# A depthwise 7x7 convolution with a squeeze-and-excite gate: who copies the PSUM banks, where the tap boxes stay, and how many buffers the rounded input has

## The chip, the core and the metric

One core of a Trainium2 chip runs the whole program. The metric is the device time of one execution in microseconds (us); lower is better. Engines are named as in the profile: PE is TensorE's matmuls and PEld its weight loads, DVE is VectorE, ACT is ScalarE, POOL is GpSimd, SP is SyncE, which issues the DMAs.

## What is computed

`x` has 16 images of 64 channels of 256 x 256 numbers (float32). The reference, cut to what matters:

```python
xm = dwconv(x, w7, b7, 3) + dwconv(x, w5, b5, 2) + dwconv(x, w3, b3, 1)   # per channel
y = mean(xm, axis=(2, 3))
y = relu(y @ fc1_w.T + fc1_b)
y = sigmoid(y @ fc2_w.T + fc2_b)
out = einsum('nchw,oc->nohw', xm * y[:, :, None, None], w1x1) + b1x1
return out + x
```

The three depthwise convolutions are added into one 7x7 kernel per channel. The gate `y` of an image needs the sums over all of that image's convolved channels, so the mix by `w1x1` of an image can only start when its convolution is finished.

## The kernel before

**Tiling.** The work runs in 256 steps t: 16 images n of 16 quads q, a quad being four channels. Step t convolves quad q of image n, and after it the step *mixes* u = t - 16, a stripe of the image before (image 0 has no mix; the last 16 mixes run by themselves as a tail). Each of the four channels of a quad has 32 partitions and one PSUM bank, c = 0 to 3.

**The convolution on PE** (`conv_slots`, matmul at L574) has 36 slots of four matmuls, one for each channel, each with its own weight load. Input and taps are split into a rounded part and a rest, so that three products make up the float32 result: slots 0 to 11 multiply the rounded input `hi` by the rounded taps `whi`, slots 12 to 23 `hi` by the rest of the taps `wlo`, slots 24 to 35 the rest of the input `lo` by `whi`. In slot 0, before the weights of bank c are loaded, PE waits until bank c of the convolution before has been copied out. In the first image the banks alternate between two PSUM tensors; from the second on the mix has the other four banks, and there is one set for the convolution.

**The mix on PE** (`mix_quad`, L592) is 32 matmuls of transposed pieces `zT` of the kept result by gated weights `w2`.

**The order on each engine is written out by hand**; every engine works its queue in order:

- VectorE, step t: `add` of u - 1 (L431, mix plus bias plus `x` into `xres`), four transposes of `Y` into `zT` (L422), `x_in(t+1)` (edges at L398, transposes of `xin` into `xT` at L405 and L413), then `evacuate_last(t)`: the copy of bank 3 with the bias into `Y` (L485) and a sum over it (L488).
- ScalarE, step t: `w_hi(t+1)` (L334), `x_hi(t+1)` (L327, the rounded copy of `xT` into one of two buffers of `hi`, after convolution t - 1), then `evacuate(t)`: the copies of banks 0, 1, 2 with bias and with the sum in the accumulator (L343), bank by bank as `conv_done` counts.
- GpSimd, step t: `w_lo(t)` (L312, after slot 23 of convolution t - 1, by `wlo_used`), `x_lo(t)` (L304, after convolution t - 1).
- SP, step t: `load_res(u)` (L233), `store_out(u-1)` (L240), a wait for `w_lo(t+1)` and the load of the tap box of quad t + 3 (L227), a wait for the transposes of `x_in(t+1)` and the load of x for t + 3 (L223). The boxes of all 16 quads are the same in every image, but they have two buffers and are loaded again in every step.

**The head of an image** (`first_step`, t = 16 n) puts the small matmuls of the gate between slots of the convolution: at slot 4 the sums (L606, after all copies, the last sum and the first half of VectorE's `add`), at slot 12 fc1 (L610), at slot 20 fc2 (L615). Two steps at a time stand in a hardware loop on PE, so an odd and an even step differ by the loop's jump.

Of the kernel before, what the change touches and what calls it, by code (L numbers as in the profile page):

```python
# [20 lines left out]
def conv_se_kernel(nc, x, w7, b7, w5, b5, w3, b3, fc1_w, fc1_b, fc2_w, fc2_b, w1x1, b1x1, out):  # L21
    f32 = mybir.dt.float32
    f32r = mybir.dt.float32r
# [9 lines left out]
    NC = 4  # L33
# [25 lines left out]
    with ctx:  # L59
# [87 lines left out]
        wlo_done = sem("wlo_done")  # L147
        wlo_used = sem("wlo_used")
        conv_done = sem("conv_done")
        evac_done = sem("evac_done")  # L150
        last_evac = sem("last_evac")
        last_sum = sem("last_sum")

# [53 lines left out]

        def box_all(par):
            return bass.AP(boxes, par * BOX, [[2 * BOX, P], [1, BOX]])

        def box_halves(par):
            return bass.AP(boxes, par * BOX, [[2 * BOX, P], [CW // 2, 2], [CW, BR], [1, CW // 2]])

# [3 lines left out]
        def _(sp):  # L217
# [8 lines left out]
            def load_box(t):  # L226
                sp.dma_start(boxes[:, t % 2], b_quads[t % NQ]).then_inc(box_loaded[t % 2], 16)  # L227

# [57 lines left out]
        @block_.gpsimd  # L286
        def _(pool):
            nc.gpsimd.memset(stage[0], 0.0).then_inc(stage_zeroed, 1)
            for ap in (ident, dup_h, dup_o, fc1T[:, :]):
                nc.gpsimd.memset(ap, 0.0).then_inc(consts_made, 1)  # L290
            nc.gpsimd.memset(ones[:, :], 1.0).then_inc(consts_made, 1)
            nc.gpsimd.memset(all1, 1.0).then_inc(consts_made, 1)
            pool.wait_ge(consts_made, 6)
            for ap, pattern in ((ident, [[-1, C]]), (dup_h, [[-32, 2], [0, 4], [-1, 32]]),
                                (dup_o, [[0, 2], [-1, C]])):
                nc.gpsimd.affine_select(out=ap, in_=ap, compare_op=ALU.not_equal, fill=1.0, base=0,
                                        pattern=pattern, channel_multiplier=1).then_inc(consts_made, 1)

            def x_lo(t):

                need(pool, conv_done, 4 * t)
                for h, (a, z) in enumerate(PARTS):
                    pool.wait_ge(hi_done, 2 * t + h + 1)
                    nc.gpsimd.tensor_tensor(lo[:, G * a:G * z, 0:KW], xT[:, G * a:G * z],  # L304
                                            hi[:, t % 2, G * a:G * z, 0:KW].bitcast(f32), ALU.subtract
                                            ).then_inc(lo_done, 1)

            def w_lo(t):
                pool.wait_ge(whi_done, 2 * t + 2)
                need(pool, wlo_used, t)  # L310
                for put, box in ((middle, box_all), (sides, box_halves)):
                    nc.gpsimd.tensor_tensor(put(wlo, TAB, 0), box(t % 2),  # L312
                                            put(whi, 2 * TAB, t % 2 * TAB).bitcast(f32),
                                            ALU.subtract).then_inc(wlo_done, 1)

            pool.wait_ge(pads_zeroed, 5)
            for t in range(NT):
                w_lo(t)
                x_lo(t)

        @block_.scalar
        def _(act):
            def x_hi(t):
                need(act, conv_done, 4 * t - 4)
                for h, (a, z) in enumerate(PARTS):
                    act.wait_ge(tin_done, 6 * t + 2 * h + 4)
                    nc.scalar.activation(hi[:, t % 2, G * a:G * z, 0:KW], xT[:, G * a:G * z], ACT.Copy  # L327
                                         ).then_inc(hi_done, 1)

            def w_hi(t):  # L330
                act.wait_ge(box_loaded[t % 2], 16 * (t // 2) + 16)
                need(act, conv_done, 4 * t - 4)
                for put, box in ((middle, box_all), (sides, box_halves)):
                    nc.scalar.activation(put(whi, 2 * TAB, t % 2 * TAB), box(t % 2), ACT.Copy).then_inc(whi_done, 1)  # L334
# [12 lines left out]
            def gates(n):  # L347
# [19 lines left out]
        def _(dve):  # L367
# [14 lines left out]
            for ap in (edges[:, :, :, :].rearrange("p a r w -> p (a r w)"),  # L382
                       hi[:, :, :, KW:SL].bitcast(f32).rearrange("p h v k -> p (h v) k"),
                       lo[:, :, KW:SL].bitcast(f32),
# [72 lines left out]
            def gate_head(n):  # L457
# [32 lines left out]

            for t in range(NT):
# [13 lines left out]
                if head:  # L505
                    weights(t // NQ)
                evacuate_last(t)

# [14 lines left out]
        def _(pe):  # L523
# [29 lines left out]

            def windows(src, c, par, r, s):
                size, off = (PER, 0) if src is lo else (2 * PER, par * PER)
                first = 2 * s * SL + (KW, 0, SL, 1)[r + 1]
                return bass.AP(src, 32 * c * size + off + first, [[size, 32], [4 * SL, JW], [1, KW]])

            def conv_slots(t, par, mix, a, b):
                for k in range(a, b):  # L560
# [8 lines left out]
                    for c in range(NC):  # L569
                        if k == 0 and c < NC - 1:  # L570
                            need(pe, evac_done, 3 * t - 2 + c if mix else 3 * t - 5 + c)
                        if k == 0 and c == NC - 1:
                            need(pe, last_evac, t if mix else t - 1)
                        last = mm(bank(c, par, mix), taps(w, c, par, r, s), windows(src, c, par, r, s),  # L574
                                  start=(k == 0), stop=(k == LAST))
# [21 lines left out]
            def first_step(n, conv):  # L597
# [3 lines left out]
                if conv:  # L601
                    conv_slots(t, 0, True, 0, 4)
                pe.wait_ge(evac_done, 3 * t)
                pe.wait_ge(last_sum, t)
                need(pe, out_done, 2 * u - 1)
                mm(ps_se[0:C, 0:1], sums[:, :], ones[:, :], start=True, stop=True).then_inc(se_sum, 1)  # L606
                if conv:
                    conv_slots(t, 0, True, 4, 12)
                pe.wait_ge(mean_done, n)
                mm(ps_se[:, 1:2], fc1T[:, :], mean[:, :], start=True, stop=True).then_inc(se_fc1, 1)  # L610
                if conv:
                    conv_slots(t, 0, True, 12, 20)
# [54 lines left out]
```

## Time and profile before

| what | value |
|---|---|
| median of 3 runs | 3053.18 us (3051.62 to 3053.67) |
| the profiled execution | 3052.08 us, of which 3050.3 us are the span of its instructions |
| busy share of the span | PE 98%, PEld 70%, DVE 78%, ACT 40%, POOL 46% |
| granted TensorE clock, mean over the span | 0.987 |
| DMA | 828.80 MB, queue q1 90.4% of the 16 engines' span |

A row of instructions reads: start (in a timeline), busy time, engine, line, operation, output <- inputs, shapes, count, and in square brackets how long the engine was idle ahead of it and which instruction ended that. A row with a count has several instructions merged.

### The profile page before, as it was taken

How to read it: one execution, taken by the hardware profiler on the slowest of the kernel's cores; microseconds unless marked ns; L12 is line 12 of the kernel's file. 1: busy time of each engine (PE TensorE's matmuls, PEld its weight loads, DVE VectorE, ACT ScalarE, POOL GpSimd, SP SyncE). 2: the span in 40 equal slices, each digit the busy share in tenths (PEclk: the TensorE clock that was granted, in tenths of full speed). 3: DMA queues.
4: the chain of work that ended last, by engine and by line, in shares of the span. 5: the costliest groups of instructions: out<-in, count | busy, mean ns of one | idle time of the engine just before them, and what ended most of it. 6: DMA issues, size and time to landing. Idle time of an engine off the chain costs nothing.

```text
span 3050.3 us, 104640 instructions
## 1 busy us (share of the span) xinstructions
PE 2988.5 (98%) x45200; PEld 2142.2 (70%) x45200; DVE 2365.7 (78%) x4186; ACT 1228.2 (40%) x2594; POOL 1412.2 (46%) x1038
## 2 busy tenths in 40 slices
PE   7999999999999999999999999999999999999986
PEld 6977777777777777777777777777777777777741
DVE  6678777787777777877777777778787787787876
ACT  3544444434434444344443443444434434444310
POOL 4554444444444444454444444544444444444420
PEclk9999999999999999999999999999999999999986
DMA  4379999999999999999999999999999999999989
GB/s 137 122 229 284 279 282 282 276 285 278 280 282 282 281 278 283 275 286 280 278 285 275 284 284 276 284 276 283 280 281 283 275 285 280 280 282 279 285 233 320
DMA packets 156655, 828.80 MB, mean 272 GB/s; under 512 B 25408, under 2 KB 58176, under 8 KB 58176
## 3 DMA queue, kind: packets, MB, share of 16 engines
q1 hardware_dynamic: 156544, 827.73, 90.4%
q14 instruction: 91, 0.75, 0.1%
q8 instruction: 20, 0.33, 0.0%
HBM read 557.88 MB, written 269.75 MB: 271 GB/s over the span
## 4 chain that ended last, share of the span: by engine, by line
PE 95%; DMA 3%; SPq 1%; ACT 0%; DVE 0%; issue 0%; DVEq 0%; ACTq 0%
PE ps_conv L574 78%; PE ps_mix L592 15%; PE ps_mix L574 2%; DMA out_dram<-xres 1%; DMA out_dram<-xin 1%; DMA xin<-in_x_dram 0%; SPq L233 0%; DMA box_scratch<-Y 0%; DMA xres<-in_x_dram 0%; DVE xres L431 0%; SPq L249 0%; PE ps_mix L610 0%; SPq L240 0%; ACT Y L343 0%; PE ps_mix L606 0%; PE ps_mix L615 0%
## 5 line engine op out<-in xcount | busy, mean ns | idle before, releaser
L304 POOL TENSOR_TENSOR lo<-xT,hi 128x1088 fp32r<-128x1088 f32 (+1 forms) x512 | 1146.7, 2264 | 490.8 <-PE ps_conv L574 475.4
L327 ACT ACTIVATE hi<-xT 128x1088 fp32r<-128x1088 f32 (+1 forms) x512 | 542.8, 1091 | 1426.0 <-DVE xT L413 1426.0
L574 PE MATMUL ps_conv<-hi,whi 32*128 32x512 f32 x11904 | 893.7, 422 | 6.8 <-ACT hi L327 5.7
L574 PEld LDWEIGHTS ps_conv<-hi,whi 32*128 32x128 f32 x11904 | 639.7, 186 | 328.6 <-ACT Y L343 199.8
L574 PE MATMUL ps_conv<-hi,wlo 32*128 32x512 f32 x11904 | 855.1, 411 | 0.0
L574 PE MATMUL ps_conv<-lo,whi 32*128 32x512 f32 x11904 | 841.6, 407 | 0.0
L574 PEld LDWEIGHTS ps_conv<-lo,whi 32*128 32x128 f32 x11904 | 677.5, 186 | 112.6
L574 PEld LDWEIGHTS ps_conv<-hi,wlo 32*128 32x128 f32 x11904 | 662.7, 186 | 124.2
L312 POOL TENSOR_TENSOR wlo<-boxes,whi 128x160 fp32r<-128x160 f32 x512 | 261.4, 534 | 1022.4 <-PE ps_conv L574 992.6
L431 DVE SCALAR_TENSOR_TENSOR xres<-ps_mix,ob,xres 128x1024 f32<-128x1024 f32 x496 | 614.0, 1280 | 126.3 <-PE ps_mix L592 113.8
L405 DVE STREAM_TRANSPOSE xT<-xin 128x512 f32<-128x512 f32 (+1 forms) x1024 | 638.2, 661 | 0.0
L422 DVE STREAM_TRANSPOSE zT<-Y 128x512 f32<-128x512 f32 x992 | 616.9, 678 | 0.0
L343 ACT ACTIVATE Y<-ps_conv,cbias 128x512 f32<-128x512 f32 x744 | 524.0, 729 | 159.1 <-PE ps_conv L574 159.1
L485 DVE TENSOR_SCALAR Y<-ps_conv,cbias 128x512 f32<-128x512 f32 x248 | 186.4, 751 | 468.3 <-PE ps_conv L574 468.3
L592 PE MATMUL ps_mix<-zT,w 32*64 32x512 f32 x7936 | 507.7, 610 | 15.1 <-DVE xres L431 8.2
L592 PEld LDWEIGHTS ps_mix<-zT,w 32*64 32x64 f32 x7936 | 149.9, 132 | 256.0 <-issue 223.1
L488 DVE TENSOR_REDUCE sums<-Y 128x1 f32<-128x512 f32 x256 | 175.7, 686 | 8.8
L343 ACT ACTIVATION_READ_ACCUMULATOR Y<-ps_conv,cbias 128x1 f32 x744 | 147.6, 198 | 0.0
L334 ACT ACTIVATE whi<-boxes 128x160 fp32r<-128x160 f32 x512 | 145.2, 341 | 0.0
L398 DVE COPY edges<-xin 128x40 f32<-128x40 f32 (+1 forms) x512 | 89.4, 218 | 21.1 <-POOL lo L304 15.0
L413 DVE STREAM_TRANSPOSE xT<-edges 128x64 f32<-128x64 f32 x512 | 84.0, 202 | 0.0
L592 PE MATMUL ps_mix<-xT,w 32*64 32x512 f32 x256 | 38.1, 1045 | 14.8 <-DVE xres L431 7.7
(66 smaller groups left out, 309.8 us busy)
## 6 DMA issues: line engine op xcount, KB each, us to landing
xin<-in_x_dram SPq DMA_DIRECT2D x256, 1024.0 KB, 5.5
xres<-in_x_dram SPq DMA_DIRECT2D x496, 512.0 KB, 7.7
out_dram<-xres SPq DMA_DIRECT2D x496, 512.0 KB, 6.0
boxes<-box_scratch SPq DMA_DIRECT2D x256, 80.0 KB, 2.0
xin<-in_x_dram SPq DMA_DIRECT2D x16, 512.0 KB, 9.1
out_dram<-xin SPq DMA_DIRECT2D x16, 512.0 KB, 9.9
box_scratch<-Y SPq DMA_DIRECT2D x1, 1280.0 KB, 8.1
Y<-in_L_conv_b_dram SPq DMA_DIRECT2D x3, 0.2 KB
```

What stands on the lines that cost most here:

```text
L304: nc.gpsimd.tensor_tensor(lo[:, G * a:G * z, 0:KW], xT[:, G * a:G * z], hi[:, t % 2, G * a:G * z, 0:KW].bitcast(f32), ALU.subtract).then_i ...
L312: nc.gpsimd.tensor_tensor(put(wlo, TAB, 0), box(t % 2), put(whi, 2 * TAB, t % 2 * TAB).bitcast(f32), ALU.subtract).then_inc(wlo_done, 1)
L327: nc.scalar.activation(hi[:, t % 2, G * a:G * z, 0:KW], xT[:, G * a:G * z], ACT.Copy).then_inc(hi_done, 1)
L334: nc.scalar.activation(put(whi, 2 * TAB, t % 2 * TAB), box(t % 2), ACT.Copy).then_inc(whi_done, 1)
L343: nc.scalar.activation(kept(ch, n % 2), bank(c, q % 2, n > 0).rearrange("p (j k) -> p k j", k=KW), ACT.Identity, bias=cbias[:, ch:ch + 1], ...
L405: nc.vector.transpose(dst, src).then_inc(tin_done, 1)
L422: nc.vector.transpose(dst, src).then_inc(tz_done, 1)
L431: nc.vector.scalar_tensor_tensor(out=part, in0=ps_mix[:, 2 * i:2 * i + 2].rearrange("p t e -> p (t e)"), scalar=ob1[:, 0:1], in1=part, op0 ...
L485: nc.vector.tensor_scalar(kept(ch, n % 2), src, cbias[:, ch:ch + 1], None, ALU.add).then_inc(last_evac, 1)
L488: nc.vector.reduce_sum(sums[:, ch:ch + 1], kept(ch, n % 2), axis=mybir.AxisListType.XY).then_inc(last_sum, 1)
L574: last = mm(bank(c, par, mix), taps(w, c, par, r, s), windows(src, c, par, r, s), start=(k == 0), stop=(k == LAST))
L592: last = mm(ps_mix[C * b:C * b + C, r], w2[32 * r:32 * r + 32, h], z_part(alt, b, h)[32 * r:32 * r + 32], start=(h == 0), stop=(h == 1))
```

## The change

VectorE copies banks 2 and 3, ScalarE banks 0 and 1; the sums over what VectorE copied are made by ScalarE, in a pass over `Y` in SBUF with the accumulator, and VectorE's own sum goes. `boxes` has room for all 16 quads, so each box is loaded once, in the first image. `hi` has one buffer: `x_hi(t)` waits until slot 23 of the convolution before has read it (`hi_used`, which takes the place of `wlo_used`). In the head of an image the small matmuls move from slots 4, 12, 20 to 6, 14, 22.

```diff
-        hi = sb("hi", [P, 2, U * G, SL], f32r)
+        hi = sb("hi", [P, U * G, SL], f32r)
-        boxes = sb("boxes", [P, 2, BOX])
+        boxes = sb("boxes", [P, NQ, BOX])
...
                 if t + 3 < NT:
-                    sp.wait_ge(wlo_done, 2 * t + 4)
-                    load_box(t + 3)
+                    if t + 3 < NQ:
+                        sp.wait_ge(wlo_done, 2 * t + 4)
+                        load_box(t + 3)
                     sp.wait_ge(tin_done, 6 * t + 12)
                     load_x(t + 3)
...
             def w_lo(t):
                 pool.wait_ge(whi_done, 2 * t + 2)
-                need(pool, wlo_used, t)
+                need(pool, hi_used, t)
...
             def x_hi(t):
-                need(act, conv_done, 4 * t - 4)
+                need(act, hi_used, t)
...
-                for c in range(NC - 1):
+                for c in range(2):
                     ch = NC * q + c
                     act.wait_ge(conv_done, 4 * t + c + 1)
                     nc.scalar.activation(kept(ch, n % 2), bank(c, q % 2, n > 0).rearrange("p (j k) -> p k j", k=KW),
                                          ACT.Identity, bias=cbias[:, ch:ch + 1], accum_out=sums[:, ch:ch + 1]
                                          ).then_inc(evac_done, 1)
+                for c in range(2, NC):
+                    ch = NC * q + c
+                    act.wait_ge(vec_evac, 2 * t + c - 1)
+                    nc.scalar.activation(kept(ch, n % 2), kept(ch, n % 2), ACT.Copy, accum_out=sums[:, ch:ch + 1]
+                                         ).then_inc(sum_done, 1)
...
-            def evacuate_last(t):
-                n, ch = t // NQ, NC * (t % NQ) + NC - 1
-                dve.wait_ge(conv_done, 4 * t + 4)
+            def evacuate_two(t):
+                n = t // NQ
                 if n:
                     dve.wait_ge(tz_done, 4 * (t - NQ) + 4)
-                src = bank(NC - 1, t % 2, n > 0).rearrange("p (j k) -> p k j", k=KW)
-                nc.vector.tensor_scalar(kept(ch, n % 2), src, cbias[:, ch:ch + 1], None, ALU.add
-                                        ).then_inc(last_evac, 1)
-                dve.wait_ge(last_evac, t + 1)
-                nc.vector.reduce_sum(sums[:, ch:ch + 1], kept(ch, n % 2), axis=mybir.AxisListType.XY
-                                     ).then_inc(last_sum, 1)
+                for c in range(2, NC):
+                    ch = NC * (t % NQ) + c
+                    dve.wait_ge(conv_done, 4 * t + c + 1)
+                    src = bank(c, t % 2, n > 0).rearrange("p (j k) -> p k j", k=KW)
+                    nc.vector.tensor_scalar(kept(ch, n % 2), src, cbias[:, ch:ch + 1], None, ALU.add
+                                            ).then_inc(vec_evac, 1)
...
-                        if k == 0 and c < NC - 1:
-                            need(pe, evac_done, 3 * t - 2 + c if mix else 3 * t - 5 + c)
-                        if k == 0 and c == NC - 1:
-                            need(pe, last_evac, t if mix else t - 1)
+                        if k == 0 and c < 2:
+                            need(pe, evac_done, 2 * t - 1 + c if mix else 2 * t - 3 + c)
+                        if k == 0 and c >= 2:
+                            need(pe, vec_evac, 2 * t - 3 + c if mix else 2 * t - 5 + c)
...
                     if k == 23:
-                        last.then_inc(wlo_used, 1)
+                        last.then_inc(hi_used, 1)
...
                 if conv:
-                    conv_slots(t, 0, True, 0, 4)
-                pe.wait_ge(evac_done, 3 * t)
-                pe.wait_ge(last_sum, t)
+                    conv_slots(t, 0, True, 0, 6)
+                pe.wait_ge(evac_done, 2 * t)
+                pe.wait_ge(sum_done, 2 * t)
                 need(pe, out_done, 2 * u - 1)
```

## Rows read from the trace of the kernel before

**Rows 1.** The page's first part: busy us (share of the span) x instructions.
```profile
PE 2988.5 (98%) x45200; PEld 2142.2 (70%) x45200; DVE 2365.7 (78%) x4186; ACT 1228.2 (40%) x2594; POOL 1412.2 (46%) x1038
```

**Rows 2.** The page's chain that ended last: shares of the span by line.
```profile
PE ps_conv L574 78%; PE ps_mix L592 15%; PE ps_mix L574 2%; DMA out_dram<-xres 1%; DMA out_dram<-xin 1%; DMA xin<-in_x_dram 0%; SPq L233 0%; DMA box_scratch<-Y 0%; DMA xres<-in_x_dram 0%; DVE xres L431 0%; SPq L249 0%; PE ps_mix L610 0%; SP
```

**Rows 3.** Timeline of ScalarE and VectorE, 1506.5 to 1509 us.
```profile
1506.63 0.74 ACT L343 ACTIVATE Y<-ps_conv,cbias 128x512 f32<-128x512 f32 x1 [0.63 <-PE ps_conv L574]
...
1508.03 0.74 ACT L343 ACTIVATE Y<-ps_conv,cbias 128x512 f32<-128x512 f32 x1
1508.63 0.22 ACT L343 ACTIVATION_READ_ACCUMULATOR Y<-ps_conv,cbias 128x1 f32 x1
...
1506.83 0.75 DVE L485 TENSOR_SCALAR Y<-ps_conv,cbias 128x512 f32<-128x512 f32 x1 [1.93 <-PE ps_conv L574]
1507.62 0.69 DVE L488 TENSOR_REDUCE sums<-Y 128x1 f32<-128x512 f32 x1
```

**Rows 4.** Timeline, PE's weight loads in short windows from 1508.4, and of 12 slots.
```profile
1508.59 0.18 PEld L574 LDWEIGHTS ps_conv<-hi,whi 32*128 32x128 f32 x2 [0.81 <-ACT Y L343]
...
1508.90 0.19 PEld L574 LDWEIGHTS ps_conv<-hi,whi 32*128 32x128 f32 x4
...
1508.59 3.10 PEld L574 LDWEIGHTS ps_conv<-hi,whi 32*128 32x128 f32 x48 [0.81 <-ACT Y L343]
```

**Rows 5.** Timeline, weight loads behind a small matmul of a head, 357.3 to 357.4.
```profile
357.33 0.19 PEld L574 LDWEIGHTS ps_conv<-hi,whi 32*128 32x128 f32 x4
```

**Rows 6.** Timeline, weight loads in short windows: two steps and the next starts.
```profile
368.38 0.18 PEld L574 LDWEIGHTS ps_conv<-hi,whi 32*128 32x128 f32 x2 [0.81 <-ACT Y L343]
...
368.90 0.19 PEld L574 LDWEIGHTS ps_conv<-hi,whi 32*128 32x128 f32 x4 [0.33 <-ACT Y L343]
...
380.09 0.18 PEld L574 LDWEIGHTS ps_conv<-hi,whi 32*128 32x128 f32 x2 [0.81 <-ACT Y L343]
...
391.46 0.18 PEld L574 LDWEIGHTS ps_conv<-hi,whi 32*128 32x128 f32 x2 [0.81 <-ACT Y L343]
...
391.76 0.30 PEld L574 LDWEIGHTS ps_conv<-hi,whi 32*128 32x128 f32 x8
...
402.96 0.18 PEld L574 LDWEIGHTS ps_conv<-hi,whi 32*128 32x128 f32 x2 [0.81 <-ACT Y L343]
```

**Rows 7.** Timeline, weight loads of the first and last such start of 238.
```profile
184.51 0.18 PEld L574 LDWEIGHTS ps_conv<-hi,whi 32*128 32x128 f32 x2 [0.81 <-issue]
...
184.98 0.30 PEld L574 LDWEIGHTS ps_conv<-hi,whi 32*128 32x128 f32 x8 [0.29 <-ACT Y L343]
...
2923.49 0.18 PEld L574 LDWEIGHTS ps_conv<-hi,whi 32*128 32x128 f32 x2 [0.81 <-ACT Y L343]
...
2923.76 0.19 PEld L574 LDWEIGHTS ps_conv<-hi,whi 32*128 32x128 f32 x4
```

**Rows 8.** Timeline around slot 23 of one convolution, GpSimd and ScalarE.
```profile
1515.30 1.03 POOL L312 TENSOR_TENSOR wlo<-boxes,whi 128x160 fp32r<-128x160 f32 x2 [3.94 <-PE ps_conv L574]
1515.36 2.12 ACT L327 ACTIVATE hi<-xT 128x1088 fp32r<-128x1088 f32 x2 [6.06 <-DVE xT L413]
```

**Rows 9.** Timeline, weight loads in the head of an image, 354 to 381.
```profile
355.61 1.04 PEld L574 LDWEIGHTS ps_conv<-hi,whi 32*128 32x128 f32 x16 [0.81 <-ACT Y L343]
...
357.13 0.19 PEld L606 LDWEIGHTS ps_mix<-ones,sums 128*64 128x64 f32 x2 [0.48 <-DVE xres L431]
...
359.53 0.30 PEld L610 LDWEIGHTS ps_mix<-mean,fc1T 64*128 64x128 f32 x2 [0.40 <-issue]
```

**Rows 10.** Timeline in the first image: ScalarE's hi and the next convolution.
```profile
103.87 2.12 ACT L327 ACTIVATE hi<-xT 128x1088 fp32r<-128x1088 f32 x2 [3.79 <-DVE xT L413]
...
106.12 3.09 PEld L574 LDWEIGHTS ps_mix<-hi,whi 32*128 32x128 f32 x48
```

**Rows 11.** Stretches, middle and tail: us, busy (x) by engine, PEclk, DMA, GB/s.
```profile
1500.00:1650.00 150.00, 150.00 (x2306) 107.33 (x2298) 118.00 (x210) 61.76 (x128) 71.51 (x52) 1.00 0.94 282
2960.00:3050.00 90.00, 57.57 (x408) 14.30 (x392) 60.06 (x73) 0.00 (x0) 0.00 (x0) 0.65 0.98 319
```

More of the change, by code:

```diff
@@ L147, in conv_se_kernel @@
         wlo_done = sem("wlo_done")
-        wlo_used = sem("wlo_used")
+        hi_used = sem("hi_used")
         conv_done = sem("conv_done")
         evac_done = sem("evac_done")
-        last_evac = sem("last_evac")
-        last_sum = sem("last_sum")
+        vec_evac = sem("vec_evac")
+        sum_done = sem("sum_done")
         tz_done = sem("tz_done")
@@ L206, in sides, with box_all, box_halves @@
             return bass.AP(tab, off + 5 * CW + CW // 2, [[size, P], [SUB - CW // 2, 2], [CW, BR], [1, CW // 2]])
[L208 to L212, printed above, removed]
+        def box_all(q):
+            return bass.AP(boxes, q * BOX, [[NQ * BOX, P], [1, BOX]])
+        def box_halves(q):
+            return bass.AP(boxes, q * BOX, [[NQ * BOX, P], [CW // 2, 2], [CW, BR], [1, CW // 2]])
         block_ = ctx.enter_context(nc.Block())
@@ L226, in load_box @@
             def load_box(t):
-                sp.dma_start(boxes[:, t % 2], b_quads[t % NQ]).then_inc(box_loaded[t % 2], 16)
+                sp.dma_start(boxes[:, t], b_quads[t]).then_inc(box_loaded[t % 2], 16)
             def load_res(u):
@@ L309, in w_lo @@
                 pool.wait_ge(whi_done, 2 * t + 2)
-                need(pool, wlo_used, t)
+                need(pool, hi_used, t)
                 for put, box in ((middle, box_all), (sides, box_halves)):
-                    nc.gpsimd.tensor_tensor(put(wlo, TAB, 0), box(t % 2),
+                    nc.gpsimd.tensor_tensor(put(wlo, TAB, 0), box(t % NQ),
                                             put(whi, 2 * TAB, t % 2 * TAB).bitcast(f32),
@@ L323, in x_hi @@
             def x_hi(t):
-                need(act, conv_done, 4 * t - 4)
+                need(act, hi_used, t)
                 for h, (a, z) in enumerate(PARTS):
                     act.wait_ge(tin_done, 6 * t + 2 * h + 4)
-                    nc.scalar.activation(hi[:, t % 2, G * a:G * z, 0:KW], xT[:, G * a:G * z], ACT.Copy
+                    nc.scalar.activation(hi[:, G * a:G * z, 0:KW], xT[:, G * a:G * z], ACT.Copy
                                          ).then_inc(hi_done, 1)
             def w_hi(t):
-                act.wait_ge(box_loaded[t % 2], 16 * (t // 2) + 16)
+                if t < NQ:
+                    act.wait_ge(box_loaded[t % 2], 16 * (t // 2) + 16)
                 need(act, conv_done, 4 * t - 4)
                 for put, box in ((middle, box_all), (sides, box_halves)):
-                    nc.scalar.activation(put(whi, 2 * TAB, t % 2 * TAB), box(t % 2), ACT.Copy).then_inc(whi_done, 1)
+                    nc.scalar.activation(put(whi, 2 * TAB, t % 2 * TAB), box(t % NQ), ACT.Copy).then_inc(whi_done, 1)
             def evacuate(t):
@@ L382, in _ @@
             for ap in (edges[:, :, :, :].rearrange("p a r w -> p (a r w)"),
[L383 removed]
+                       hi[:, :, KW:SL].bitcast(f32),
                        lo[:, :, KW:SL].bitcast(f32),
@@ L461, in gate_head @@
                 nc.vector.tensor_scalar(mean[:, :], ps_se[0:C, 0:1], 1.0 / HW, None, ALU.mult).then_inc(mean_done, 1)
-                dve.wait_ge(evac_done, 3 * NQ * n)
-                dve.wait_ge(last_evac, NQ * n)
+                dve.wait_ge(evac_done, 2 * NQ * n)
+                dve.wait_ge(vec_evac, 2 * NQ * n)
                 z_in(u, 0, 0, None)
@@ L506, in _ @@
                     weights(t // NQ)
-                evacuate_last(t)
+                evacuate_two(t)
             first = NT - NQ
@@ L552, in taps, with windows @@
                 return tab[:, a:a + P]
-            def windows(src, c, par, r, s):
-                size, off = (PER, 0) if src is lo else (2 * PER, par * PER)
+            def windows(src, c, r, s):
                 first = 2 * s * SL + (KW, 0, SL, 1)[r + 1]
-                return bass.AP(src, 32 * c * size + off + first, [[size, 32], [4 * SL, JW], [1, KW]])
+                return bass.AP(src, 32 * c * PER + first, [[PER, 32], [4 * SL, JW], [1, KW]])
             def conv_slots(t, par, mix, a, b):
@@ L569, in conv_slots @@
                     for c in range(NC):
-                        if k == 0 and c < NC - 1:
-                            need(pe, evac_done, 3 * t - 2 + c if mix else 3 * t - 5 + c)
-                        if k == 0 and c == NC - 1:
-                            need(pe, last_evac, t if mix else t - 1)
-                        last = mm(bank(c, par, mix), taps(w, c, par, r, s), windows(src, c, par, r, s),
+                        if k == 0 and c < 2:
+                            need(pe, evac_done, 2 * t - 1 + c if mix else 2 * t - 3 + c)
+                        if k == 0 and c >= 2:
+                            need(pe, vec_evac, 2 * t - 3 + c if mix else 2 * t - 5 + c)
+                        last = mm(bank(c, par, mix), taps(w, c, par, r, s), windows(src, c, r, s),
                                   start=(k == 0), stop=(k == LAST))
@@ L607, in first_step @@
                 if conv:
-                    conv_slots(t, 0, True, 4, 12)
+                    conv_slots(t, 0, True, 6, 14)
                 pe.wait_ge(mean_done, n)
@@ L611, in first_step @@
                 if conv:
-                    conv_slots(t, 0, True, 12, 20)
+                    conv_slots(t, 0, True, 14, 22)
                 pe.wait_ge(hid_done, n)
@@ L616, in first_step @@
                 if conv:
-                    conv_slots(t, 0, True, 20, 36)
+                    conv_slots(t, 0, True, 22, 36)
                 pe.wait_ge(w2_done, 2 * n)
```

2 lines of the change are left out of this document (1 added, 1 removed).

## The prediction

> **What bounds the kernel now.** I read the busy shares first. TensorE (PE) is busy for 98% of the span [rows 1], and the chain that ended last is the convolution's matmuls at L574 for 78% and the mix matmuls at L592 for 15% [rows 2]. Where PE is the chain, a gain must come out of the time between its own instructions, so I went on to one ordinary step (convolution t, then the mix of u = t - 16) in order of time. ScalarE starts on the banks of a finished convolution at 1506.63, its third copy starts at 1508.03, and the accumulator read behind it ends at 1508.63 + 0.22 = 1508.85; VectorE starts its one bank at 1506.83 [rows 3]. PE's weight loads show who needs this: the next convolution loads weights for banks 0 and 1 at 1508.59, but for bank 2 only at 1508.90, 0.05 us after ScalarE's third bank [rows 4]. PE takes its instructions in order, so bank 3 and every later load stand behind bank 2. This lag is the item on which the forecast rests.
>
> The PE row does not show it as idle time, since matmuls already issued still count as busy. The Trainium skill (Perfetto Trace Analysis, Identifying the Most-Contended Engine) says that matmul busy share is a bad measure because matmuls are pipelined, and that weight loads tell more. The trace agrees with the page: the lag stands in the load rows alone. By the PE row, all there is to win is 2% or 62 us [rows 1]; by the loads there are some 70 us in the middle.
>
> **What the lag costs.** Where nothing holds PE, after the small matmuls of a head step, the first four loads start together: x4 in 0.19 us, each about 0.18 long, so the third lags by about 0.01 [rows 5]. Here it lags by 0.31. Does that reach the end of the step? I compare two steps at the same place in the loop: one with a lag of 368.90 - 368.38 = 0.52 lasts 380.09 - 368.38 = 11.71, one with 391.76 - 391.46 = 0.30 lasts 402.96 - 391.46 = 11.50 [rows 6]. Lag 0.22 more, step 0.21 more: it is passed on whole. It occurs at 238 starts of a convolution that follow a mix, from the one at 184.51 (lag 0.47) to the one at 2923.49 (0.27) [rows 7]: 220 of 0.24 to 0.31 and 18 of 0.47 to 0.58, mostly the step after a head. The sum is 69.6 us; less 0.01 for each, 67.
>
> **The change part by part.**
> Bank 2 to VectorE. ScalarE's second copy is over about when its third starts now, 1508.03, and with the accumulator read about 0.1 later, 0.45 before the natural start at 1508.59. VectorE starts at 1506.83 and a copy takes 0.75 [rows 3]; two end by 1508.33, 0.26 before. So no bank is late, and the 67 us go. What is late next is PE's own change from mix to convolution, the 0.81 before 1508.59. That row names ScalarE, but bank 0 was copied by 1507.37 and bank 1 by 1508.14, so I leave it in place.
> VectorE's own load: minus a sum of 0.69, plus a copy of 0.75, so 0.06 x 256 = 15 us of work. It was idle for 1.93 us before its copy [rows 3] and then has to wait for the mix anyway: nothing.
> ScalarE's sums. It loses one copy with accumulator (about 0.95) and gets two passes over SBUF with accumulator. No row shows these; the two copies of hi, 1088 and 1024 elements out of SBUF, take 2.12 together [rows 8], and one of 512 out of PSUM 0.74, so with 0.22 for the accumulator each is between 0.7 (half a copy of hi) and 1.3. I take 0.95, by the PSUM copy of the same size. ScalarE then works 0.95 longer in a step where it waits 6.06 before hi [rows 8]: nothing. Without that cover up to 0.95 x 240 = 228 us. The Trainium skill (ScalarE: Activation LUTs, Step-by-step) says that ScalarE is closer to PSUM and VectorE closer to SBUF, so this change hands each the dearer side. By the table of the Trainium skill (VectorE: DVE Perf Modes, The TRN2 errata) such a pass takes (224 + 512) / 1.2 = 613 ns, an estimate that no run here shows yet; the sum would still be 2985.
> Head steps (15, every 16th step). The matmul of sums moves from slot 4 to slot 6 and waits for ScalarE's sums. Before, its weight loads at 357.13 come after 0.48 idle, for VectorE's addition; the next small matmul's come after 0.40 with no wait [rows 9]. So 0.08 x 15 = 1 us is gained. Two slots later, at about 0.25 each (48 loads, 12 slots, in 3.10 [rows 4]), and without lag it stands at about 357.3. The second copy ends 0.45 before the convolution's start at 355.61 [rows 9], and two sums of 0.95 end at 357.1; of 1.3, at 357.8, which loses 0.5 x 15 = 7 us. I take the gain of 1.
> One buffer for hi. The copy x_hi(t+1) now waits for slot 23 of convolution t, and behind it on ScalarE stand the bank copies. GpSimd's w_lo already waits for that slot and starts at 1515.30; x_hi starts at 1515.36, released by VectorE's transposes [rows 8]. So the new wait ends no later than the old one, and without the lag slot 23 comes 0.3 earlier still. In the first image, which has no mix, x_hi ends at 103.87 + 2.12 = 105.99 and the next convolution starts at 106.12 [rows 10]: a margin of 0.13, so 0 to 0.1 on 15 steps. I take 0 and keep 2 us.
> Box loads. 240 of 256 go, 80 KB of 3152 KB in a step, 2.5%. On SP's queue one issue and the wait for w_lo ahead of the x load go with each; the x load still waits for the transposes, which end at about the same time. DMA is busy 0.94 in the middle at 282 GB/s; in the tail it moves 319 GB/s [rows 11]. A step of 11.50 [rows 6] becomes 11.21. If all the 0.94 had to remain, it would need 11.50 x 0.94 x 0.975 = 10.5 us; if 0.94 is as full as it gets, 11.50 x 0.975 = 11.21, just the new step. So DMA does not stop the gain, but there is little behind it; 0.02 x 239 = 5 us are kept for the range. Nothing counted.
> The sum: the profiled execution took 3052.1 (span 3050.3 and 1.8 around it). 3052.1 - 67 - 1 = 2984. The median of the runs is 1.1 higher, so **2985 us**, 2.2% faster.
>
> **The rivals.**
> Copies late on VectorE (partial gain). Bank 3 now comes second on VectorE, with 0.26 to spare. If VectorE reaches its copies later than now or they slow each other, each 0.1 beyond that costs 0.1 x 238 = 24 us; half the gain gives 3019. For it: the margin is small and VectorE is in order. Against: it sits idle 1.93 just before.
> No change. If PE makes up the lag, or DMA at 0.94 is full and slower than by bytes, the time stays at 3052. For it: PE 98% busy [rows 1], DMA 0.94. Against: the pair of steps [rows 6].
> Slower: hi with one buffer. If x_hi is released only near the end of convolution t, the two copies on ScalarE come behind 2.12 us of it. ScalarE idles 0.63 before its copies [rows 3], so 0.3 without the lag, and has 0.45 behind them: a delay of 0.75 is free, and over 0.75 + 0.28 = 1.03 the kernel becomes slower than before. A release at the convolution's end would put the copies 2.12 us late: (2.12 - 0.75) x 239 = 327 us on top of 2985, so 3312. Against: w_lo sees slot 23 at 1515.30 [rows 8].
> More gain. If the 0.81 [rows 4] were a wait for ScalarE, 0.81 x 238 = 193 more, 2792. Against: banks 0 and 1 are free well before.
>
> **How the numbers follow.** Forecast 0.80, partial 0.09, no change 0.05, slower 0.04, more 0.02. The forecast's own range is 2974 (steps shrink a little more than the lag) to 2995 (sums in the heads 7, or DMA 5, and hi 2). The range reaches a little into the partial case: 2972 to 3005. A measurement of this kernel can tell about 0.2% from no change. Faster by over that: 0.91; within: 0.05; slower: 0.04.
>
> **What would show it.** Right: the third weight load starts within 0.02 of the first at every step; steps of about 11.05 and 11.2 in turn; VectorE's two copies end before the first load; ScalarE's wait ahead of hi is still VectorE's transposes, some 5 us; DMA no longer has the 240 loads. Wrong: loads for bank 3 released by VectorE's copy; ScalarE waiting for PE ahead of hi; a wait for DMA in the middle; the sums ending after slot 6.

## The result, and the profile after

The kernel after takes **2966.0 us** (median of 4, 2964.2 to 2967.4) where the kernel before takes 3052.4 beside it: ratio 0.9717, 95% interval 0.97 to 0.9734. Forecast were 2985 us and a range of 2972 to 3005. The sign and the main mechanism were right; the time lies 6 us under the range, and the kernel gained 86 us where 68 were worked out. The profiled execution took 2965.3 us (span 2963.5).

The page's first part, after (beside [rows 1]):

```profile
PE 2905.0 (98%) x45200; PEld 2057.9 (69%) x45200; DVE 2359.3 (80%) x4186; ACT 1388.2 (47%) x3106; POOL 1413.6 (48%) x1038
```

PE is as busy as before, at 98%: this row tells nothing of 86 us. The weight loads do. The timeline of PE's loads over two ordinary steps after:

```profile
1510.51 2.79 PEld L581 LDWEIGHTS ps_conv<-hi,whi 32*128 32x128 f32 x48 [0.81 <-ACT Y L346]
1513.35 2.93 PEld L581 LDWEIGHTS ps_conv<-hi,wlo 32*128 32x128 f32 x48
1516.34 2.94 PEld L581 LDWEIGHTS ps_conv<-lo,whi 32*128 32x128 f32 x48
...
1521.58 2.80 PEld L581 LDWEIGHTS ps_conv<-hi,whi 32*128 32x128 f32 x48 [0.81 <-ACT Y L346]
1524.42 2.94 PEld L581 LDWEIGHTS ps_conv<-hi,wlo 32*128 32x128 f32 x48
1527.41 2.95 PEld L581 LDWEIGHTS ps_conv<-lo,whi 32*128 32x128 f32 x48
```

And the same view before, in an even step (its first loads are at 1508.59 [rows 4]) and the odd one behind it:

```profile
1511.51 3.16 PEld L574 LDWEIGHTS ps_conv<-hi,wlo 32*128 32x128 f32 x48
1514.50 3.17 PEld L574 LDWEIGHTS ps_conv<-lo,whi 32*128 32x128 f32 x48
...
1522.90 0.20 PEld L574 LDWEIGHTS ps_conv<-hi,wlo 32*128 32x128 f32 x2
...
1525.96 0.20 PEld L574 LDWEIGHTS ps_conv<-lo,whi 32*128 32x128 f32 x2
```

Two things went. The 48 loads of a part take 2.8 to 2.95 where they took 3.10 to 3.17, because the loads of banks 2 and 3 had stayed about a slot behind those of banks 0 and 1 all along; in a short window at a start all four first loads now come together:

```profile
1521.58 0.19 PEld L581 LDWEIGHTS ps_conv<-hi,whi 32*128 32x128 f32 x4 [0.81 <-ACT Y L346]
```

The lag of the third load, 69.6 us summed over 238 starts before, is 1.6 after. That was forecast. The other was not: before, the part `hi` x `wlo` lasts 1514.50 - 1511.51 = 2.99 in the even step and 1525.96 - 1522.90 = 3.06 in the odd one, although nothing waits in either. After, it is 2.99 in both. Around 1320 us even steps lasted 11.32 to 11.34 and odd ones 11.43 to 11.46; they last 11.075 and 11.085 after. Less the lag at each start, the mean ordinary even step from t = 18 on took 11.07 before and after, the odd one 11.19 before and 11.08 after: some 0.115 less. So what the description of the kernel before puts down to the loop's jump (an odd and an even step differ) was not that: PE's matmuls and the loop are as before, and all but 0.01 of the difference is gone.

Where the 86.8 us of the span come from, by the first loads of t = 17 and t = 255 ([rows 7]; after, in short windows):

```profile
182.46 0.19 PEld L581 LDWEIGHTS ps_conv<-hi,whi 32*128 32x128 f32 x4 [0.81 <-issue]
...
2838.54 2.80 PEld L581 LDWEIGHTS ps_conv<-hi,whi 32*128 32x128 f32 x48 [0.81 <-ACT Y L346]
```

| stretch | before | after | gain |
|---|---|---|---|
| up to t = 17 | 184.51 | 182.46 | 2.05 |
| the 238 steps from t = 17 to 255 | 2738.98 | 2656.08 | 82.9 |
| the rest (last step, tail) | 126.81 | 124.96 | 1.85 |

Of the 82.9, 68.0 are the lag, and 119 odd steps by 0.115 are 13.7; 14 heads make up most of the last 1. In the first stretch 8 odd steps by the same 0.115 would be 0.9, an estimate (the run with the banks alone, below, reaches t = 17 at 183.31, 0.84 later than the kernel after). Some 2.5 us at the two ends were not followed further.

ScalarE, GpSimd and VectorE do what was forecast. The timeline of ScalarE and VectorE after, in the step before 1510.51:

```profile
1506.19 2.12 ACT L329 ACTIVATE hi<-xT 128x1088 fp32r<-128x1088 f32 x2 [5.21 <-DVE xT L422]
1508.75 0.74 ACT L346 ACTIVATE Y<-ps_conv,cbias 128x512 f32<-128x512 f32 x1 [0.44 <-PE ps_conv L581]
...
1510.15 0.67 ACT L353 ACTIVATE Y<-Y 128x512 f32<-128x512 f32 x1
...
1510.81 0.68 ACT L353 ACTIVATE Y<-Y 128x512 f32<-128x512 f32 x1
...
1511.46 0.56 ACT L337 ACTIVATE whi<-boxes 128x160 fp32r<-128x160 f32 x2
...
1508.83 1.41 DVE L496 TENSOR_SCALAR Y<-ps_conv,cbias 128x512 f32<-128x512 f32 x2 [1.61 <-PE ps_conv L581]
```

VectorE's two copies end at 1508.83 + 1.41 = 1510.24, 0.27 before the loads. ScalarE's sums come 0.66 apart and end after PE has started, and the wait ahead of `hi` is 5.21 where it was 6.06 [rows 8]. By the page it is still VectorE's transposes that `hi` waits for, in 1226.4 of 1234.0 us (the rest is one wait for PE, in the first image):

```profile
L329 ACT ACTIVATE hi<-xT 128x1088 fp32r<-128x1088 f32 (+1 forms) x512 | 543.0, 1092 | 1234.0 <-DVE xT L422 1226.4
```

### The profile page after: what moved, and what is told of

It reads as the page before. It is cut to its first block, busy times and chain, and to the rows that moved or that the text cites. A ratio compares the mean times of both kernels' runs of the same rounds, so it can differ in the third digit from the quotient of the medians.

```text
span 2963.5 us, 104414 instructions
## 1 busy us (share of the span) xinstructions
PE 2905.0 (98%) x45200; PEld 2057.9 (69%) x45200; DVE 2359.3 (80%) x4186; ACT 1388.2 (47%) x3106; POOL 1413.6 (48%) x1038
## 4 chain that ended last, share of the span: by engine, by line
PE 95%; DMA 3%; SPq 1%; DVE 0%; ACT 0%; issue 0%; DVEq 0%; ACTq 0%
PE ps_conv L581 77%; PE ps_mix L599 15%; PE ps_mix L581 2%; DMA out_dram<-xres 1%; DMA out_dram<-xin 1%; DMA xin<-in_x_dram 0%; DMA box_scratch<-Y 0%; SPq L233 0%; DMA xres<-in_x_dram 0%; DVE xres L440 0%; SPq L249 0%; PE ps_mix L617 0%; SPq L240 0%; PE ps_mix L622 0%; PE ps_mix L613 0%
## 5 line engine op out<-in xcount | busy, mean ns | idle before, releaser
L329 ACT ACTIVATE hi<-xT 128x1088 fp32r<-128x1088 f32 (+1 forms) x512 | 543.0, 1092 | 1234.0 <-DVE xT L422 1226.4
L581 PE MATMUL ps_conv<-hi,whi 32*128 32x512 f32 x11904 | 816.7, 418 | 6.8 <-ACT hi L329 5.7
L581 PEld LDWEIGHTS ps_conv<-hi,whi 32*128 32x128 f32 x11904 | 587.6, 186 | 308.4 <-ACT Y L346 193.5
L581 PE MATMUL ps_conv<-hi,wlo 32*128 32x512 f32 x11904 | 796.0, 408 | 0.0
L581 PEld LDWEIGHTS ps_conv<-lo,whi 32*128 32x128 f32 x11904 | 620.7, 186 | 124.8
L581 PEld LDWEIGHTS ps_conv<-hi,wlo 32*128 32x128 f32 x11904 | 611.4, 186 | 128.2
L496 DVE TENSOR_SCALAR Y<-ps_conv,cbias 128x512 f32<-128x512 f32 x496 | 349.8, 747 | 403.6 <-PE ps_conv L581 403.6
L346 ACT ACTIVATE Y<-ps_conv,cbias 128x512 f32<-128x512 f32 x496 | 353.9, 729 | 117.4 <-PE ps_conv L581 117.4
L353 ACT ACTIVATE Y<-Y 128x512 f32<-128x512 f32 x512 | 342.3, 681 | 0.0
L353 ACT ACTIVATION_READ_ACCUMULATOR Y<-Y 128x1 f32 x512 | 102.3, 200 | 0.0
L346 ACT ACTIVATION_READ_ACCUMULATOR Y<-ps_conv,cbias 128x1 f32 x496 | 94.6, 191 | 0.0
```

Source lines behind the costliest of these rows:

```text
L329: nc.scalar.activation(hi[:, G * a:G * z, 0:KW], xT[:, G * a:G * z], ACT.Copy).then_inc(hi_done, 1)
L353: nc.scalar.activation(kept(ch, n % 2), kept(ch, n % 2), ACT.Copy, accum_out=sums[:, ch:ch + 1]).then_inc(sum_done, 1)
```

## The experiments

The theory: 70 us of the gain are the lag, and some 17 are the place of `hi` in SBUF. A row of `hi` or `lo` has 33 numbers, 132 bytes, and `hi` begins at a multiple of 32 bytes, by the sizes of the tensors ahead of it; its second buffer, used in odd steps, lies 66 x 132 = 8712 bytes on, 8 more than a multiple of 16. A slot (r, s) reads 16 rows of 32 numbers, every fourth row, from an offset of 264 s bytes plus 0 for r = 0, 132 for r = 1, 128 for r = -1 and 4 for r = 2. So with the first buffer 4 of 12 slots begin on a multiple of 16 bytes, with the second 2. The rival: the loop, the second set of boxes and its DMAs, or the wait for `conv_done` make the odd steps longer.

**The banks alone.** The kernel after, with the two buffers of `hi` (and `conv_done` ahead of it) and the two buffers of boxes put back:

```diff
-        hi = sb("hi", [P, U * G, SL], f32r)
+        hi = sb("hi", [P, 2, U * G, SL], f32r)
-        boxes = sb("boxes", [P, NQ, BOX])
+        boxes = sb("boxes", [P, 2, BOX])
-                need(act, hi_used, t)
+                need(act, conv_done, 4 * t - 4)
```

> The changed kernel with the old two buffers of hi and the old two buffers of the boxes, loaded again in every step: of the change only the split of the bank copies and the moved slots of the heads are left. Theory A (two causes: the lag of the third bank, 68 us, and a second buffer of hi, which the odd steps read more slowly by 0.12 us each): about 2981 us, 15 above the changed kernel; the lag is gone at every step, and odd steps take 11.20 against 11.08 of even ones. Theory B (all of the gain is from the banks, the lag is worth 1.2 times its size): 2966, odd and even steps alike. Theory C (the last 15 us come from DMA, by the box loads): 2981 too, but with odd and even steps alike and all slower by 0.06.

2980.2 us, ratio 0.9771 (0.9758 to 0.9785) to 3050.9: 70.7 us, the lag's share. (The ratio, here and below, is to the kernel before measured beside each run, with its 95% interval.) PE's loads in an odd step and the next start:

```profile
1507.06 2.85 PEld L580 LDWEIGHTS ps_conv<-hi,whi 32*128 32x128 f32 x48 [0.81 <-ACT Y L344]
1509.98 3.00 PEld L580 LDWEIGHTS ps_conv<-hi,wlo 32*128 32x128 f32 x48
1513.04 2.91 PEld L580 LDWEIGHTS ps_conv<-lo,whi 32*128 32x128 f32 x48
...
1518.26 0.53 PEld L580 LDWEIGHTS ps_conv<-hi,whi 32*128 32x128 f32 x12 [0.81 <-ACT Y L344]
```

The lag is gone, and the odd step still lasts 11.20 with 3.06 for `hi` x `wlo`; the even one 11.075.

**One buffer of hi alone**, in the kernel before: `hi` has one buffer and `x_hi` waits for slot 23; nothing else.

```diff
-        hi = sb("hi", [P, 2, U * G, SL], f32r)
+        hi = sb("hi", [P, U * G, SL], f32r)
-                need(act, conv_done, 4 * t - 4)
+                need(act, hi_used, t)
```

> The kernel before, only with one buffer of hi (and its copy waiting for slot 23 of the convolution before); the banks are copied as before and the boxes loaded as before. Theory A (the lag and the second buffer's start address are two separate costs): the lag stays, all steps take 11.36 or so, about 3037. The rival that the single buffer makes ScalarE late: over 3052, with ScalarE waiting for PE ahead of hi. That only both together gain: 3052.

3037.4 us, 0.9946 (0.9932 to 0.9959): 17.1 us faster by itself than the 3054.5 beside it. 70.7 and 17.1 make 87.8; together the change gave 86.4. Between the two profiled executions it is less, 3050.3 - 3036.1 = 14.2 of span. The group of `hi` on ScalarE (busy us, mean ns, idle before):

```profile
L327 ACT ACTIVATE hi<-xT 128x1088 fp32r<-128x1088 f32 (+1 forms) x512 | 542.8, 1092 | 1429.0 <-DVE xT L413 1320.7 <-PE ps_conv L574 108.3
```

In 33 cases (108.3 us) the copy does wait for PE: three times in the first image, then once in each head and once in the step behind it. Slot 23 comes early enough all the same: the copy starts at least 4.7 us ahead of the next convolution there (2.3 to 2.5 in the first image) and takes 2.12. Odd and even ordinary steps are alike, 11.07 less the lag.

**Two buffers with the same remainder by 16**, in the kernel before: the second buffer 72 rows on instead of 66 (9504 bytes, a multiple of 16), with all waits as they were.

```diff
+    HR = 72
-        hi = sb("hi", [P, 2, U * G, SL], f32r)
+        hi = sb("hi", [P, 2, HR, SL], f32r)
-                size, off = (PER, 0) if src is lo else (2 * PER, par * PER)
+                size, off = (PER, 0) if src is lo else (2 * HR * SL, par * HR * SL)
```

> The kernel before, only with the second buffer of hi 72 rows of 33 numbers (9504 bytes, a multiple of 32) behind the first instead of 66 rows (8712 bytes, 8 more than a multiple of 32). Theory A, in the form that the start address of the second buffer is what slows the odd steps: they fall from 11.47 to about 11.34, the lag of the third bank stays at about 0.28, and the time falls by 14 to 16 us to about 3037. Theory B, C, and A in the form that two buffers as such cost it: no change, 3052.

3039.1 us, 0.9968 (0.9956 to 0.9981): 11.8 us faster without one buffer less and without any wait moved. By the medians that is less than the 17.1 of one buffer; in the traces the 238 steps from t = 17 take 2725.7 here, 2724.5 with one buffer and 2739.0 before, so most of the gain is there. The odd step's `hi` x `wlo` part, and the even step's behind it:

```profile
1493.16 3.15 PEld L575 LDWEIGHTS ps_conv<-hi,wlo 32*128 32x128 f32 x48
1496.15 3.16 PEld L575 LDWEIGHTS ps_conv<-lo,whi 32*128 32x128 f32 x48
...
1504.52 3.17 PEld L575 LDWEIGHTS ps_conv<-hi,wlo 32*128 32x128 f32 x48
1507.52 3.17 PEld L575 LDWEIGHTS ps_conv<-lo,whi 32*128 32x128 f32 x48
```

2.99 in the odd step, where it was 3.06 before, and 3.00 in the even one. It is the place of the second buffer, not the number of buffers.

**The one buffer 8, 16 and 4 bytes on**, in the kernel after:

```diff
+    OFF = 2
+    HB = U * G * SL + OFF
-        hi = sb("hi", [P, U * G, SL], f32r)
+        hi = sb("hi", [P, HB], f32r)
...
+                size, off = (PER, 0) if src is lo else (HB, OFF)
```

> The changed kernel, only with its one buffer of hi starting 8 bytes further on. Theory A, in the form of the start address: every step takes about 0.12 more in the 24 slots that read hi, 0.12 x 256 = 30 us, about 2996. Two buffers as such, theory B and C: no change, 2966.

> The kernel after with the base of hi 16 bytes on (base +8 gave 2997 us, the base as it is 2966 us). Theory A (what counts is the start of a slot's moving rows modulo 16 bytes): the same slots are fast as in the kernel after, each hi phase stays at 2.99 us, steps at 11.08 us, time 2966 us. Theory B (what counts is a larger line, 32 bytes): other slots become fast and slow, hi phases move away from 2.99 us, and the time lies some 10 to 30 us off 2966 us, most likely near the 2997 us of base +8.

> The kernel after with the base of hi 4 bytes on. Theory A (start modulo 16 bytes): with +4 the rows of r = -1 start at 132, r = 0 at 4, r = 1 at 136 and r = 2 at 8 bytes modulo 16 for even s, none of them 0, and for s = 1 they move by 264, which is 8 more than a multiple of 16, so r = 1 and r = 2 become the fast ones at s = 1 only: 2 of 12, as with +8; both hi phases 3.06 us, steps 11.20 us, time 2997 us. Rival B (start modulo 8 bytes is enough, or only the base of the whole tile counts): something else, 2966 us or above 3010 us.

By 8 bytes: 2997.0 us, 0.9824 (0.981 to 0.9837), all steps 11.20. By 16: 2962.4, 0.9709 (0.9693 to 0.9725), steps 11.067. By 4: 3007.2, 0.9853 (0.9837 to 0.987), steps 11.24: two fast slots, as told, but 10 us beyond the time expected. The parts after the shift by 8, and by 4:

```profile
1504.15 2.85 PEld L587 LDWEIGHTS ps_conv<-hi,whi 32*128 32x128 f32 x48 [0.81 <-ACT Y L351]
1507.07 3.01 PEld L587 LDWEIGHTS ps_conv<-hi,wlo 32*128 32x128 f32 x48
1510.13 2.92 PEld L587 LDWEIGHTS ps_conv<-lo,whi 32*128 32x128 f32 x48
```

```profile
1510.19 2.87 PEld L587 LDWEIGHTS ps_conv<-hi,whi 32*128 32x128 f32 x48 [0.81 <-ACT Y L351]
1513.11 3.04 PEld L587 LDWEIGHTS ps_conv<-hi,wlo 32*128 32x128 f32 x48
1516.19 2.95 PEld L587 LDWEIGHTS ps_conv<-lo,whi 32*128 32x128 f32 x48
```

**Slot by slot.** I take the loads to run one slot ahead, so that the time from the loads of slot k + 1 to those of slot k + 2 goes with the rows that slot k reads; the table below bears this out, since the times sort by those rows. The kernel after, in windows of about 0.02 us at slots 2 to 5 of one convolution:

```profile
1510.85 0.19 PEld L581 LDWEIGHTS ps_conv<-hi,whi 32*128 32x128 f32 x4
1511.11 0.20 PEld L581 LDWEIGHTS ps_conv<-hi,whi 32*128 32x128 f32 x3
1511.35 0.18 PEld L581 LDWEIGHTS ps_conv<-hi,whi 32*128 32x128 f32 x1
1511.60 0.20 PEld L581 LDWEIGHTS ps_conv<-hi,whi 32*128 32x128 f32 x3
```

0.26, 0.24, 0.25 belong to slots 1, 2, 3, whose rows begin 8, 0 and 4 bytes behind a multiple of 16. The mean over some 210 ordinary steps (the median of each slot's four loads), by that remainder:

| kernel (bytes in a row, bytes between moving rows) | 0 | 4 | 8 | 12 |
|---|---|---|---|---|
| after (132, 528) | 237 ns | 253 | 264 | 254 |
| after, `hi` 8 bytes on | 237 | 253 | 264 | 255 |
| after, 16 on | 237 | 252 | 263 | 251 |
| after, 4 on | 238 | 254 | 267 | 254 |
| rows of 37 numbers (148, 592) | 237 | 254 | 259 | 254 |
| rows of 36 numbers (144, 576) | 241 | 247 | none | 249 |
| rows of 40 numbers (160, 640) | 232 | 267 | none | 268 |
| rows of 44 numbers (176, 704) | 236 | 255 | none | 254 |

Which slots are fast moves with the shift, and 16 bytes bring the old pattern back. Twelve slots with 4, 6 and 2 of the first row's prices make 4 x 237 + 6 x 254 + 2 x 264 = 3000 ns, with 2, 6 and 4 of them 3054: 0.054 in each of the two parts that read `hi`, 0.11 of the 0.115 that an odd step lost. Of the 0.04 by which the shift by 4 makes a step longer than the shift by 8, its slots at 8 (267 in place of 264, four in each of two parts) are 0.024; the rest was not followed.

The Trainium skill (Advanced Engine Details and Errata, Memory Cachelines) says that SBUF has lines of 16 bytes and that it needs at least two hits on a line to absorb the latency. The trace agrees as to the 16 bytes: a run of 128 bytes touches 8 lines from a multiple of 16 and 9 from elsewhere, and only the former is fast. By two hits, however, 4 and 12 (a line with one number at one end) would be dearer than 8 (two at both ends); the table has it the other way round.

**Other rows.** If only the beginning counted, longer rows in `hi` and `lo` should make more slots fast: rows of 36, 40 or 44 numbers let r = 0 and r = 1 begin on a multiple of 16, half of all slots; rows of 37 leave a third.

```diff
-    SL = KW + 1
+    SL = 36
-                first = 2 * s * SL + (KW, 0, SL, 1)[r + 1]
+                first = 2 * s * SL + (SL - 1, 0, SL, 1)[r + 1]
```

> The changed kernel, only with rows of 36 numbers (144 bytes) in hi and lo instead of 33, so that the windows of the slots with row offset 0 start at multiples of 32 bytes and those with row offset 1 at multiples of 16. If a start at a multiple of 16 is what makes a slot faster: 18 of 36 slots fast instead of 12, 30 ns each, 6 x 0.03 x 256 = 46 us less, about 2920. If only a multiple of 32 counts (half of the windows of today's fast slots): 9 slots twice as fast as now and the others slow, 26 us less, 2940. If the start address is not it: 2966.

> The changed kernel, only with rows of 40 numbers (160 bytes) in hi and lo: the windows of both row offsets 0 and 1 start at multiples of 32 bytes. If 16 is what counts: as with rows of 36, about 2920. If 32 counts: 18 slots at about 220 ns, 0.4 us less in each step, about 2860, if DMA (0.94 busy) lets the step go down to 10.7. If the start address is not it: 2966.

> The kernel after with rows of 37 numbers in hi and lo (148 bytes, so that a moving window takes every fourth row, 592 bytes apart, where it is 528 now, 576 with rows of 36 and 640 with rows of 40). The starts that are multiples of 16 bytes are as many as now, 4 of 12 slots. Theory A (only the start counts): 2966 us, steps 11.08 us, fast slots 237 ns and the others 254 ns. Theory B (the distance of the rows prices the slots that do not start on such a multiple: 254 ns at 528, 248 at 576, 265 at 640 bytes): the slow slots lie at another price, and at 250 to 262 ns the time is 2950 to 2990 us; a price off the line through 248 and 265 would say that it is not the distance alone.

> The kernel after with rows of 44 numbers (176 bytes, moving rows 704 bytes apart) and, for room, the tap boxes in two buffers again (worth nothing in the run that undid them alone). Half of the 36 slots start on a multiple of 16 bytes, as with rows of 36 and 40. Slots measured so far, aligned and at 4 or 12 bytes beyond: 237 and 254 ns with moving rows 528 or 592 bytes apart, 241 and 248 at 576, 231 and 267 at 640. Theory A (what counts of the distance is its largest power of two: 16 for 528 and 592, 64 for 576 and 704, 128 for 640): 241 and 248 ns, steps of 10.91 us, 2930 us. Rival B (the distance itself, the prices drifting apart above 576): 231 and 267 ns or further apart, steps of 11.09 us or more, 2970 us or more. Rival C (neither): 237 and 254 ns, 2945 us.

Rows of 36: **2930.0 us, 0.9597 (0.9584 to 0.961)**, faster than both kernels, with steps of 10.913. Rows of 40: 2972.3, 0.973 (0.9717 to 0.9744), a miss by 50 us. Rows of 37: 2962.2, 0.9705 (0.9689 to 0.9721). Rows of 44 (boxes in two buffers): 2934.6, 0.9612 (0.9596 to 0.9628). PE's loads with rows of 36, then 40:

```profile
1502.34 2.74 PEld L581 LDWEIGHTS ps_conv<-hi,whi 32*128 32x128 f32 x48 [0.81 <-ACT Y L346]
1505.13 2.88 PEld L581 LDWEIGHTS ps_conv<-hi,wlo 32*128 32x128 f32 x48
1508.07 2.89 PEld L581 LDWEIGHTS ps_conv<-lo,whi 32*128 32x128 f32 x48
```

```profile
1503.74 2.76 PEld L581 LDWEIGHTS ps_conv<-hi,whi 32*128 32x128 f32 x48 [0.81 <-ACT Y L346]
1506.58 2.92 PEld L581 LDWEIGHTS ps_conv<-hi,wlo 32*128 32x128 f32 x48
1509.57 2.92 PEld L581 LDWEIGHTS ps_conv<-lo,whi 32*128 32x128 f32 x48
```

A part takes 2.94 at 36 and 2.99 at 40. The beginning is the rule in all of them, but its price depends on how far apart the rows lie: 528, 592 and 704 bytes are alike, 576 narrows the gap to 7 ns, 640 widens it to 36. Neither the distance nor its power of two orders these (576 and 704 share a 64 and differ), so of the last run's three theories the third holds by its slots (its time was put 10 us too high). A multiple of 32 bytes is worth no more than one of 16: with rows of 36 the slots of r = 0 begin on a multiple of 32 and those of r = 1 16 beyond one, and both take 241 to 242 ns. The shift by 16 could not tell these apart, since rows 528 bytes apart fall on both kinds in turn. What 576 and 640 do to the price stays open.

**The boxes put back**, in the kernel after: two buffers, loaded in every step.

```diff
-        boxes = sb("boxes", [P, NQ, BOX])
+        boxes = sb("boxes", [P, 2, BOX])
-                    if t + 3 < NQ:
-                        sp.wait_ge(wlo_done, 2 * t + 4)
-                        load_box(t + 3)
+                    sp.wait_ge(wlo_done, 2 * t + 4)
+                    load_box(t + 3)
```

> The changed kernel, only with the boxes in two buffers again and loaded in every step, behind the wait for w_lo. Theory A: the box loads were worth nothing, 2966, with DMA's share in the middle above 0.94. Theory C (DMA gave the last 15 us): about 2981, all steps slower by 0.06 and waits for DMA in the middle.

2967.5 us, 0.9728 (0.9714 to 0.9741), against 2966.0. A stretch of the middle (engines' busy time, PEclk, DMA share, GB/s), after and then with the boxes loaded again:

```profile
1500.00:1650.00 150.00, 150.00 (x2376) 107.13 (x2372) 122.41 (x221) 71.56 (x162) 73.86 (x54) 1.00 0.94 280
```

```profile
1500.00:1650.00 150.00, 150.00 (x2376) 107.09 (x2372) 122.39 (x221) 71.58 (x162) 73.87 (x54) 1.00 0.97 288
```

The DMA engines take the 240 loads at 0.97 and PE sees nothing of it.

**ScalarE's sums made twice**, in the kernel after:

```diff
+                    nc.scalar.activation(kept(ch, n % 2), kept(ch, n % 2), ACT.Copy, accum_out=sums[:, ch:ch + 1]
+                                         ).then_inc(pre_sum, 1)
+                    act.wait_ge(pre_sum, 2 * t + c - 1)
```

> The changed kernel, only with each of ScalarE's two sums over SBUF made twice in a row (the second one counts), 1.8 us more of ScalarE's time in a step. The step of the prediction that ScalarE's idle time ahead of hi covers the sums: ordinary steps stay at 11.08, and only the 15 heads and the last one wait for the sums, about 1 us each: 2966 to 2985. If the sums were on the path of every step: 1.8 x 256 = 460 us more, 3420.

2983.4 us, 0.9773 (0.976 to 0.9786). Ordinary steps stay at 11.085 and 11.075; each head is 13.635 where it was 12.435, and 15 x 1.2 = 18 is all of the loss. ScalarE's last sum and PE's load for the matmul of sums in that head:

```profile
352.03 0.69 ACT L357 ACTIVATE Y<-Y 128x512 f32<-128x512 f32 x1
352.60 0.20 ACT L357 ACTIVATION_READ_ACCUMULATOR Y<-Y 128x1 f32 x1
```

```profile
353.05 0.19 PEld L617 LDWEIGHTS ps_mix<-ones,sums 128*64 128x64 f32 x2 [1.61 <-DVE xres L444]
```

The row names VectorE; what it waits for is the sum that ends at 352.80, for the edit added nothing but sums. In the kernel after, the last sum of that head ends 0.65 ahead of the load, at 349.71, and the load has no more than 0.40 idle:

```profile
349.50 0.21 ACT L353 ACTIVATION_READ_ACCUMULATOR Y<-Y 128x1 f32 x1
...
350.36 0.19 PEld L613 LDWEIGHTS ps_mix<-ones,sums 128*64 128x64 f32 x2 [0.40 <-DVE xres L440]
```

## Why the prediction was right in sign and 19 us off

- **The lag** [rows 4, 6, 7] was right in place and in size: 67 forecast, 68 found, passed on whole, and 70.7 by the run with the banks alone. Of the two steps of [rows 6], taken to be at the same place in the loop, the first (t = 33) stands ahead of the loop; after the change both places last 11.085, so the comparison holds.
- **Bank 2 to VectorE** was right: 0.26 to spare forecast, 0.27 measured. VectorE's load did not grow by 15 us but fell from 2365.7 to 2359.3 [rows 1], since its two copies overlap (1.41 for both, not 0.75 twice). It cost nothing either way.
- **ScalarE's sums** were taken at 0.95 each, with 0.7 as the lower end; they come 0.66 apart, just below it. The cover named (the idle time ahead of `hi`) is what takes them: doubled, they cost an ordinary step nothing. The estimate of 613 ns for a pass from the Trainium skill (VectorE: DVE Perf Modes, The TRN2 errata) is under the 681 ns that the profile shows. It was not the dearer side for ScalarE either: its copy out of PSUM takes 729, though that one adds a bias and reads in another order.
- **The heads**: 1 us forecast; the wait ahead of the matmul of sums fell from 0.48 [rows 9] to 0.40, as told. The sums end 0.65 ahead of that load; that they count there, and only there, is shown by the run that doubles them.
- **One buffer for hi: the step that failed.** "I take 0 and keep 2 us" counted the new wait and nothing else. The wait was indeed worth 0. But the place of the second buffer was itself what made odd steps dearer, and without it 119 + 8 of them are 0.115 shorter, 14.6 us; the run with one buffer alone puts it at 17.1 by its medians and 14.2 by its trace. The trace of before had it: the two steps set side by side for the lag [rows 6] are both odd, so that the 0.21 between them is rightly lag alone, but the even step between them lasts 391.46 - 380.09 = 11.37, 0.13 less than the 11.50 of the one that follows, and this was laid on the loop without asking where within the step it lies. The steps "of about 11.05 and 11.2 in turn", named as a sign of being right, are what the banks alone give (11.075 and 11.20). The parts of one odd and one even step, side by side, would have shown it in the `hi` rows and not in the `lo` rows.
- **The boxes**: nothing forecast, nothing found (2967.5 against 2966.0).
- **The ends**: nothing was counted for the start and the tail; they gave 2.05 and 1.85, of which an estimated 0.9 are odd steps of the first image.
- **The rivals.** The one on the slower side (`hi` with one buffer, 3312) needed a release near the convolution's end. That never came: in the kernel after `hi` waits for PE once, with one buffer alone 33 times, and then for slot 23, early enough to cost nothing. The 0.81 ahead of each start stayed 0.81, although bank 1 was copied by 1510.19: it was not ScalarE that it waited for, though the row names it.

So 2985 - 2966 = 19 is 14.6 for the odd steps, 3 at the ends beyond them, 1 of lag, and less than 1 between the executions.

## What to carry to other kernels

Before a buffer is taken away or added, look at where each of its copies begins: with matmuls that read short rows, the remainder of the row's start by 16 bytes set 237 or 254 to 264 ns for the same 512 columns, and a second buffer can shift it unseen. When two kinds of steps differ in length, cut them into parts until the part that differs is found, and look which operand only that part reads. The length of a row is a knob worth a run of its own: 12 bytes of padding and one index gave 36 us here, but 28 bytes gave nothing (2972 against 2966), so it has to be tried.

## What the hardware showed that was not expected

- The start of the moving rows in SBUF prices a slot of four matmuls: 237 ns at a multiple of 16 bytes, 254 at 4 or 12 beyond, 264 at 8 beyond (rows 528 bytes apart), at a granted clock of 1.00. Why 8 is dearer than 4 and 12 is open.
- The distance between the moving rows changes both prices: 241 and 248 ns at 576 bytes, 232 and 267 at 640, 237 and 254 at 528, 592 and 704. Why is open.
- Two copies out of PSUM behind each other on VectorE take 1.41 us, not 2 x 0.75; a pass over SBUF with accumulator on ScalarE takes 681 ns (the copy out of PSUM 729), and with the read of the accumulator they follow each other every 0.66.
